# Layer 0: front pieces issued behind the gate products instead of in front of them

### Which function is being tuned?

```python
h = relu(adj @ (x @ Wg0 + bg0)); h = relu(adj @ (h @ Wg1 + bg1))
for p in range(1, 5):
    wins = h[:, :nw * p, :].reshape(B * nw, p, H)      # nw = 128 // p
    for x_t in steps_of(wins):
        i, f, g, o = split(x_t @ Wih.T + h_ @ Whh.T + bias)
        c = sigmoid(f) * c + sigmoid(i) * tanh(g)
        h_ = sigmoid(o) * tanh(c)
    h[:, last node of each window] = h_
x = x + h
```

### What does the change do?

In TensorE's queue a stream's front piece of a step is issued after the gate products of that step. In VectorE's queue the piece's add is issued after the cell update, ahead of the search and the state write. ScalarE's queue is as before: gates, front, tanh.

```diff
@@ tensor
                 for step in lstm:
                     for s in S:
+                        gates(s, i, step)
                         if front_of(i, step):
                             front(s, front_of(i, step))
-                        gates(s, i, step)
@@ vector
                 for step in lstm:
                     for s in S:
+                        cell_of(s, i, step)
                         if front_of(i, step):
                             front(s, front_of(i, step))
-                        cell_of(s, i, step)
                         search.advance(dve, r, search_beside[part][step][s])
```

### What did one profiled run look like?

How to read it: one execution, slowest core, us unless ns; L and a number is a source line. 1 busy time by engine, 2 the same in 40 slices (tenths; PEclk the granted TensorE clock), 3 DMA queues, 4 the chain that set the end, 5 groups by cost and what they waited for, 6 DMA issues and landing times. The chain is left out here.

```text
span 2189.6 us, 28055 instructions
## 1 busy us (share of the span) xinstructions
PE 1861.9 (85%) x7903; PEld 1277.2 (58%) x7903; DVE 1365.7 (62%) x5368; ACT 1273.7 (58%) x3263; POOL 433.3 (20%) x980
## 2 busy tenths in 40 slices
PE   4777777599999989999998808898696999999999
PEld 3555666457475656565664505565344776676676
DVE  6888888767887888778777876667482222221121
ACT  4666666476666656675656407877674444444542
POOL 3444444401321222121111302222000000000000
PEclk9999999999999999999999958999797999999999
DMA  5000000000000000000000000000140000000000
GB/s 203 1 1 1 1 1 1 1 1 0 1 1 0 1 0 1 1 1 1 1 1 1 0 6 39 39 20 39 34 143 17 20 20 11 20 20 11 20 20 20
DMA packets 14201, 39.42 MB, mean 18 GB/s; under 512 B 2784, under 2 KB 5216, under 8 KB 13664
## 3 DMA queue, kind: packets, MB, share of 16 engines
q1 hardware_dynamic: 14048, 37.65, 4.8%
HBM read 20.86 MB, written 16.78 MB: 17 GB/s over the span
## 5 line engine op out<-in xcount | busy, mean ns | idle before, releaser
L1330 ACT ACTIVATE layer_gates<-layer_bank,layer_weights_gate_bias 128x256 f32<-128x256 f32 (+2 forms) x624 | 331.1, 560 | 162.2 <-PE layer_bank L1273 154.2
L1273 PE MATMUL layer_bank<-layer_state,layer_weights_w_hh 128*128 128x256 f32 (+2 forms) x768 | 275.7, 441 | 0.0
L2037 PE MATMUL layer_bank<-layer_mixed,layer_w 128*128 128x512 f32 x512 | 223.5, 592 | 0.0
L1014 ACT ACTIVATE layer_normed<-network_x,layer_norm_shift,layer_norm_scale 128x128 f32<-128x128 f32 x400 | 164.7, 482 | 85.8 <-DVE layer_norm_shift L1006 85.8
L1271 PE MATMUL layer_bank<-layer_nodes_by_two,layer_weights_w_ih 128*128 128x512 f32 x416 | 199.2, 600 | 12.6 <-DVE layer_nodes_by_two L1411 12.6
L1000 POOL TENSOR_TENSOR layer_norm_scale<-layer_norm_variance,constant_neg_half 128x8 f32<-128x8 f32 x50 | 86.7, 1734 | 603.1 <-DVE layer_norm_variance L995 603.1
L1273 PEld LDWEIGHTS layer_bank<-layer_state,layer_weights_w_hh 128*128 128x128 f32 x768 | 147.5, 192 | 69.1 <-issue 34.0
L1336 ACT ACTIVATE layer_cell_tanh<-layer_cell 128x256 f32<-128x256 f32 (+2 forms) x176 | 90.0, 511 | 127.8 <-DVE layer_cell L1393 65.9
L2037 PEld LDWEIGHTS layer_bank<-layer_mixed,layer_w 128*128 128x128 f32 x512 | 95.5, 190 | 111.4 <-issue 111.4
L1271 PE MATMUL layer_bank<-layer_nodes_by_four,layer_weights_w_ih 128*128 128x256 f32 x480 | 140.1, 385 | 17.8 <-DVE layer_nodes_by_four L1434 11.2
L2154 DVE COPY layer_last<-layer_bank 128x512 f32<-128x512 f32 x32 | 22.1, 690 | 210.6 <-PE layer_bank L2048 210.6
(11 more groups left out here) (373 smaller groups left out, 4135.8 us busy)
## 6 DMA issues: line engine op xcount, KB each, us to landing
x_kept<-network_x SPq DMA_DIRECT2D x16, 512.0 KB, 2.6
network_x<-x_kept SPq DMA_DIRECT2D x16, 512.0 KB, 3.6
result<-network_x SPq DMA_DIRECT2D x32, 256.0 KB, 2.0
layer_weights_w_ih<-in_w_ihT SPq DMA_DIRECT2D x1, 1024.0 KB, 24.2
layer_weights_w_hh<-in_w_hhT SPq DMA_DIRECT2D x1, 1024.0 KB, 25.7
layer_w<-in_l_w SPq DMA_DIRECT2D x1, 512.0 KB, 4.0
layer_w<-in_l_w SPq DMA_DIRECT2D x1, 256.0 KB, 3.9
layer_weights_wg<-in_wg SPq DMA_DIRECT2D x2, 64.0 KB, 24.7
```

The costliest lines, as they stand in the source:

```text
L1014: ins = self.nc.scalar.activation(out[:, b, :], x[:, b, :], ACT.Relu, bias=self.shift[s][:, b:b + 1], scale=self.scale[s][:, b:b + 1])
L1273: mm = MM(out, w_hh[:, p - 1, q * P:(q + 1) * P], state[s][:, 0:columns_of(p)], start=False, stop=True)
L1330: activated[s].done(A(gate[s][:, q, 0:n], gate_bank(s, step, q)[:, 0:n], ACT.Tanh if q == 2 else ACT.Sigmoid, bias=bias[:, k:k + 1]), (i, ...
L2037: mm = MM(to[:], w2[:, k, m * P:(m + 1) * P], T2[s][:, k, :, :], start=(k == 0), stop=(k == 1))
```

### How fast was the old version?

| | |
|---|---|
| median of 3 runs | 2191.98 us |
| the profiled execution's own time, its span | 2191.33 us, 2189.6 us |
| TensorE busy in the span | 1861.9 us (85%) |
| VectorE busy | 1365.7 us (62%) |
| ScalarE busy | 1273.7 us (58%) |
| granted TensorE clock, mean | 0.964 |
| layer 0's recurrent products, first and last start | 472.4 us, 1256.3 us |

### What was expected?

TensorE, busy 369.66 of 400.00 us, was taken to bound layer 0. To 2192 us came 6.6 us at seven transitions and 7 us of ScalarE delays, 2205.6 us, given as 2205 us; range 2190 to 2219 us.

### What happened to the run time?

The kernel now needs 0.80% more time.

The changed kernel takes 2209.85 us (median of 4 runs, 2207.18 to 2211.90) against 2192.39 us (4 runs) for the kernel before: 17.5 us more, ratio 1.0080 with a 95% interval of 1.0068 to 1.0092. It is slower, by more than the 2205 us foretold and inside the range of 2190 to 2219 us.

The account below looks back on a forecast made before the run.

Parts of the forecast that it names:

- The 8.8 us of waits ahead of front pieces go, and TensorE only idles later: Layer 0, four iterations: TensorE's waits directly before front pieces go, 2.2 us an iteration, little of it reaching the end.
- One front piece more behind the point that VectorE sets, about 0.95 us in each of seven transitions, 6.6 us: Between the second stream's p=2 gates and the iteration's last gates: its mix no longer runs in TensorE's free time, 6.6 us.
- ScalarE's relu and tanh at p=3 come later, 1 us an iteration, 7 us: At p=3, lin0's bias add stands behind gate products, front products and cell update; tanh and state come 0.6 to 2 us later.
- the 2.2 us an iteration is kept, 2177 us: At the boundary VectorE starts earlier or has slack, ScalarE's delays are hidden: 15 us goes; faster by over 0.3%, chance 0.11.

### Why was the prediction right, and where it was not?

The change costs 17.5 us (2192.39 to 2209.85 us), by three causes. The largest is TensorE's granted clock, which stands at its lower level behind waits that the change made longer or moved: about 9 us in the places where it lost, of which 6.0 us, before p=2, is shown by an experiment. The second is a delayed bias add that holds ScalarE at p=3, 8.8 us less 1.2 us that comes back at p=3 of other iterations, 7.6 us. The third is one piece of filler work that now runs behind a wait at p=4, 3.6 us. About 1.9 us is gained elsewhere.

The words used: layer 0 has 8 iterations, 0 to 7, each with two streams and with steps of p=1, 2, 3 and 4. A front piece is filler work beside a step, for the next iteration: mix, lin0, lin1 and agg1; "back" pieces belong to the last iteration. A boundary is the passage from one iteration to the next, up to the first gate products of p=2. The figures by stretch are lags behind the kernel before, read in one profiled execution of each kernel.

**"The 8.8 us of waits ahead of front pieces go, and TensorE only idles later": held.** They fell to 0.5 us in the same 400 us, and the wait for the last p=1 state grew from 5.7 to 16.5 us. VectorE, busy 97 to 98% of the stretch at the boundary in both kernels, sets the start of p=2.

**"One front piece more behind the point that VectorE sets, about 0.95 us in each of seven transitions, 6.6 us": the step that failed, in place and number.** The point that counts is not the start of p=2 but the second stream's start of p=4, where TensorE waits 1.97 us for VectorE in the even iterations: the lin1 piece ran ahead of that wait and now runs behind it. It costs 0.9 us in each of four even iterations, 3.6 us. In the odd ones a later wait of 1.2 us shrinks to 0.3 us and takes it up, and nothing is added. With back and mix pieces back in front of the gates the 0.9 us stayed; with only VectorE's order changed it was 0.00 in iterations 0 to 5. So it belongs to TensorE's order of lin1 and what follows; that it is the lin1 piece is read from the timelines, as no run moved it alone. With the boundary's wait filled, p=2 added nothing in iterations 1 to 5: no piece is extra there.

**"ScalarE's relu and tanh at p=3 come later, 1 us an iteration, 7 us": right mechanism, and a sum near the measured 7.6 us, but not 1 us an iteration.** At step (3,0), from the first stream's relu on, ScalarE had no idle time before the change: it took relu and tanh of the second stream without a wait. Now it stands 0.75 us for the bias add, since that add starts 0.42 us after the cell update and takes 0.68 us. Through the banks that ScalarE frees and the state that comes later, TensorE falls 2.3 us behind in iterations 0, 2 and 4 and 1.9 us in 6, 8.8 us in all. Putting lin0 alone back in front made p=3 of iterations 0, 2 and 4 add 0.05 us at most. VectorE's order alone, with TensorE's as before, added 1.8 of the 2.3 us. In iterations 1, 3 and 5 the change gains 0.4 us, 1.2 us in all: the kernel before had a wait of 3.46 us there and the lower clock behind it, and the delay breaks that wait into 1.04, 1.64 and 1.21 us, behind which the clock stays at 1.00. The prediction had no such gain, so its nearness in the sum is luck.

**Left out: the granted clock.** "TensorE only idles later" was taken to cost nothing. But at one boundary five waits (1.46, 0.69, 0.62, 0.90 and 0.51 us) became 0.25 and 4.45 us, little more in all, and behind waits of 3.8 to 4.5 us, in iterations 1 to 5, the clock stood at 1.2 instead of 2.4 GHz: six matmul instructions took 5.49 us in place of 2.84. This cost 6.0 us. It is shown by filling the wait with products that are thrown away: VectorE's state came no sooner, the clock stayed at 1.00, p=2 added nothing in these iterations, and the kernel took 2204.95 us, 4.9 us less. The Trainium skill, "TensorE: Matmul & The Clock Gate", section "HAM oscillation — how this bites in real kernels", describes this form, there with waits for DMA: a long wait between bursts of products lets the clock gate close, and each next burst starts at half rate. The trace agrees in iterations 1 to 5, here with a wait for VectorE: 4.45 us of it, then 5.49 us in place of 2.84.

Two more losses go with the clock, though no run isolates them. At p=4 of iteration 0 it is 1.7 us beyond the 0.9 us of the piece. In the seven kernels with an edit, the change among them, the clock fell close behind the start of p=4 in 15 iterations, and in exactly these p=4 added 1.7 us on top of its usual 0 or 0.9 us. At p=3 of iteration 7, which has no front pieces, it is 1.4 us: behind a wait of the same length as before (3.57 us) a window of 12 us has a clock of 0.72, against 0.86 before.

These are gross losses. The kernel before had falls of its own in iterations 1, 3 and 5, which the change is free of. Over all of layer 0, TensorE's time at the lower level grew only from about 27 to 37 us, so a total hides most of this; the places have to be compared one by one.

**The clock also hid the other cause.** With the lin0 pieces put back the kernel was not faster but took 2212.35 us, since the time at the lower clock rose from about 37 to 65 us. With the waits before p=2 filled as well it took 2201.09 us. A theory that is right in the trace could have been dropped on the time alone.

The sum for layer 0: 7.6 us at p=3 of iterations 0 to 6, 6.0 us of clock at p=2, 3.6 us for the piece at p=4, 1.7 and 1.4 us with the clock at p=4 and p=3, 1.3 us at p=2 of iterations 6 and 7, less 1.9 us gained up to p=1, makes 19.6 us within rounding; 1.6 us comes back later, for which no cause was sought. The predicted 13.6 us came from two terms, of which the first was 3 us too large and in the wrong place and the second 0.6 us too small, without the clock. That the total lay near is in part luck.

**The strongest way to the other side, "the 2.2 us an iteration is kept, 2177 us", did not happen:** up to the end of p=1 only 0.1 to 0.7 us an iteration is gained, since VectorE is full there (16.98 of 17.30 us).

**Still open:** why the clock falls behind some waits of about 2 us at p=4 and not behind others of the same length in other iterations; what the 1.3 us at p=2 of iterations 6 and 7 is (in iteration 6 it stayed with the wait filled); and why, with lin0 put back, p=3 of iterations 1, 3 and 5 adds 1.3 to 1.5 us.

### What carries over to other kernels?

Moving filler work from ahead of a wait to behind it may change the sum of the idle time little (4.2 to 4.7 us at one boundary here), but it joins short waits into a long one; on TensorE read the granted clock behind the longest wait before calling such a move free. An add that another engine's in-order queue waits for belongs ahead of the local update, where its engine still idles, if its data are there by then. And when one part of a change is undone and the time does not move, compare the traces stretch by stretch: a gain can be real and be given back by the clock.

### What did the runs show of the hardware?

Products whose result is thrown away, 3.7 us of them put into a wait of TensorE at each of five boundaries and half of that at a sixth, made this kernel faster, by 4.9 us in one form and 11.3 us in the other. The clock can fall behind waits much shorter than these: at p=4 it fell behind a wait of 1.98 us in one iteration of the changed kernel, and not in three others. The order of two queues has to be judged together: VectorE's alone cost 3 us (ratio 1.0013), TensorE's alone 36 us (ratio 1.0164), both 17.5 us. The traces repeat so exactly that the same wait and the same loss return to within 0.05 us from iteration to iteration and from kernel to kernel: at p=4 of the even iterations it is 0.89 or 2.55 us wherever lin1 stands behind the gates, the larger being the smaller plus 1.66 us at the lower clock.
